# Reordering the passage from graph aggregation to expert tiles in a fused graph-and-expert layer

**Profile.** How to read it: one execution, slowest core, us unless ns; L and a number is a source line. 1 busy time by engine, 2 the same in 40 slices (tenths; PEclk the granted TensorE clock), 3 DMA queues, 4 the chain that set the end, 5 groups by cost and what they waited for, 6 DMA issues and landing times.

```text
span 543.4 us, 15788 instructions
## 1 busy us (share of the span) xinstructions
PE 492.1 (91%) x4314; PEld 451.1 (83%) x4315; DVE 349.5 (64%) x1522; ACT 265.1 (49%) x801; POOL 266.3 (49%) x299
## 2 busy tenths in 40 slices
PE   3799999999999999676889999999999999999950
PEld 1378798989898889576888999999999999999940
DVE  3166787878787858884668455554455446777745
ACT  1214464645555654344354555555555555555530
POOL 2000007575747573651367777777644554545440
PEclk9989999999999999787899999999999999999995
DMA  8996568788786842257387888879777789999738
GB/s 333 426 329 227 216 241 269 267 277 289 263 286 219 313 157 63 79 144 235 102 215 184 237 226 225 225 197 281 215 214 213 221 274 286 298 299 298 258 130 326
DMA packets 70952, 129.79 MB, mean 239 GB/s; under 512 B 10496, under 2 KB 38400, under 8 KB 66688
## 3 DMA queue, kind: packets, MB, share of 16 engines
q1 hardware_dynamic: 61168, 107.68, 63.1%
q0 software_dynamic: 8448, 17.45, 8.9%
q10 hardware_dynamic: 1296, 4.19, 2.0%
HBM read 98.21 MB, written 22.69 MB: 223 GB/s over the span
## 4 chain that ended last, share of the span: by engine, by line
PE 79%; DVE 9%; issue 4%; DMA 3%; SPq 2%; ACT 1%; DVEq 1%; POOL 0%; POOLq 0%
PE bank L675 20%; PE bank L687 20%; PE bank L578 19%; PE bank L565 8%; PE bank L545 5%; PE bank L665 3%; PE bank L519 2%; PE bank L511 1%; DMA adj_sb<-expert_out 1%; DMA adj_sb<-routed 1%; DVE adj_sb L1253 1%; SPq L333 1%; SPq L344 1%; DMA b_router_sb<-in_b_router 1%; DMA expert_out<-adj_sb 0%
## 5 line engine op out<-in xcount | busy, mean ns | idle before, releaser
L462 POOL DMA_INDIRECT routed<-payload,slot x128 | 131.1, 1024 | 145.8 <-DVE slot L1054 103.4
L484 POOL DMA_INDIRECT expert_out<-adj_sb x136 | 131.1, 964 | 113.4 <-ACT adj_sb L831 93.3
L675 PE MATMUL bank<-w_sb,adj_sb 128*128 x1088 | 146.4, 278 | 4.5 <-issue 1.7
L687 PE MATMUL bank<-adj_sb 128*128 128x128 f32 x1088 | 145.7, 277 | 0.0
L578 PEld LDWEIGHTS bank<-proj_sb,adj_sb 128*128 128x128 f32 x1024 | 127.5, 196 | 18.6 <-DVE proj_sb L969 3.4
L675 PEld LDWEIGHTS bank<-w_sb,adj_sb 128*128 128x128 f32 x1088 | 133.2, 193 | 7.3 <-issue 6.8
L687 PEld LDWEIGHTS bank<-adj_sb 128*128 128x128 f32 x1088 | 134.3, 194 | 0.0
L578 PE MATMUL bank<-proj_sb,adj_sb 128*128 128x128 f32 x1024 | 130.1, 280 | 3.2 <-DVE proj_sb L969 3.2
L831 ACT ACTIVATE adj_sb<-adj_sb 128x128 f32<-128x128 f32 x136 | 54.6, 402 | 123.5 <-DVE adj_sb L1242 121.5
L1253 DVE TENSOR_SCALAR adj_sb<-bank,adj_sb 128x128 f32<-128x128 f32 x272 | 82.8, 346 | 46.6 <-PE bank L687 42.9
L837 ACT ACTIVATE adj_sb<-bank,adj_sb 128x128 f32<-128x128 f32 x272 | 82.5, 353 | 0.9 <-PE bank L687 0.9
(11 more groups left out here) (122 smaller groups left out, 375.5 us busy)
## 6 DMA issues: line engine op xcount, KB each, us to landing
adj_sb<-in_w1b_t SPq DMA_DIRECT2D x136, 258.0 KB
adj_sb<-in_adj_t SPq DMA_DIRECT2D x32, 1024.0 KB, 6.9
adj_sb<-routed SPq DMA_DIRECT2D x136, 65.0 KB
adj_sb<-expert_out SPq DMA_DIRECT2D x14, 512.0 KB
x<-in_x SPq DMA_DIRECT2D x8, 512.0 KB, 8.3
x_t_sb<-in_x_t SPq DMA_DIRECT2D x8, 512.0 KB, 5.2
x<-z_sb SPq DMA_DIRECT2D x8, 512.0 KB, 3.5
payload<-payload SPq DMA_DIRECT2D x8, 512.0 KB, 7.0
```

Source lines behind the costliest of these rows:

```text
L462: pool.indirect_dma_start(routed[:, :], bass.IndirectOffsetOnAxis(ap=slot[:, par, k, t:t + 1], axis=0), payload[:, par, k, t, :], None).th ...
L484: pool.indirect_dma_start(expert_out[:, :], bass.IndirectOffsetOnAxis(ap=dest[:, s:s + 1], axis=0), y_out[:, s, :], None).then_inc(returne ...
L675: m = pe.matmul(bank[6 + (c + 1) % 2][:, 0:D], h_t[:, (c + 1) % 2, j * P:(j + 1) * P], w2_sb[:, cols(col + j * D, D)], start=(j == 0), sto ...
L687: m = pe.matmul(bank[2 * ((c + 1) % 2) + half][:, j * P:(j + 1) * P], w1[:, (c + 1) % R, n * P:(n + 1) * P], rt_t[:, (c + 1) % 2, :], star ...
```

**Starting point.**

- time, median of 3 runs: 546.84 us (544.54 to 548.67)
- profiled execution, its own time: 545.13 us
- its span: 543.4 us
- TensorE busy over the span: 492.1 us (91%)
- VectorE busy over the span: 349.5 us (64%)
- 200 to 240 us: TensorE busy, granted clock: 34.63 of 40 us, 0.87
- 240 to 260 us: TensorE busy, granted clock: 11.65 of 20 us, 0.78
- 380 to 420 us: TensorE busy, VectorE busy, granted clock: 40.00 and 19.96 of 40 us, 1.00
- ScalarE's copy of a turned tile, mean of 136: 274 ns

**Reference program.**

```python
x = x + gnn(layernorm(x), adj)          # x: 8 x 1024 x 128, adj: 8 x 1024 x 1024
x = x + ffn(layernorm(x))

def gnn(x, adj):
    norm = (adj.sum(-1) + 1e-6) ** -0.5
    f_hom = (adj @ ((x @ theta) * norm)) * norm
    gate = sigmoid(x @ W_t + b_t)
    return elu(gate * f_hom + (1 - gate) * (x @ W_h))

def ffn(x):                              # 8 experts, hidden 512, top 2 of each row
    s = x @ Wg.T + bg
    p, e = softmax and indices of the two largest scores
    return sum over the two of p * (relu(x @ W1[e].T + b1[e]) @ W2[e].T + b2[e])
```

**Patch.**

- The tile loads of turn 0 are issued ahead of the copies that belong to batches 6 and 7: the sync queue no longer waits for batch 6's second norm before them. That copy of payload rows goes to ScalarE's queue.
- b2 gets a buffer of its own and is loaded at the start.
- The first table is computed in pieces early in the step of batch 6 instead of late in it and in the step of batch 7.
- The step of batch 7 has functions of its own on TensorE, ScalarE and VectorE (`last_step`) with another order, and turns the first tile before its last two blocks.
- The tail of batch 7 and the second table (now 14 pieces instead of 8) are cut so that one piece stands behind each of tiles 0 to 35; the first 40 tiles are written out, not looped.
- All turned tiles use one bank (4) with a wait for the copy before; bank 5 serves batch 7's transposes, router and ranks. The hidden layer's banks swap between even and odd tiles.

```diff
-        b2_sb = in_adj(1, NE * D)
+        b2_sb = sb("b2_sb", [P, NE * D])
...
+        last_ps = bank[5]
+        last_gate_ps = last_ps[:, 0:T * NE]
+        last_rank_ps, last_total_ps = last_ps[:, 128:128 + T * NE], last_ps[:, 256:256 + NE]
...
-            for c in range(R + 1):
-                tile_step(0, c)
-                beside(c)
-            ends = [1, *cuts, TURNS - 1]
+            for tau in range(BESIDE * R + 1):
+                tile_step(max(0, (tau - 1) // R), tau - R * max(0, (tau - 1) // R))
...
             sp.dma_start(w2_sb[:, :], w2_t).then_inc(s_wexp, 16)
+            sp.dma_start(b2_sb[:, :], b2).then_inc(s_bias, 16)
...
-            step(B - 1, 1, nxt2=False, nxt3=False)
...
             sp.wait_ge(adj_used, QT * (B - 1))
             load_turn(0)
-            sp.wait_ge(adj_used, QT * B)
-            sp.dma_start(b2_sb, b2).then_inc(s_bias, 16)
+            keep(B - 2, 0)
+            load_turn(1)
             keep(B - 1, 1)
-            load_turn(1)
-            copy_rows(B - 1, 1)
             with sp.Fori(2, FULL_TURNS - 2) as i:
                 load_turn(i)
...
+            def last_step(b, par, tile_step):
+
+                aggregate(b, par, 0, range(0, 7))
+                turn_x1(b - 1, 1 - par, range(2))
+                aggregate(b, par, 0, range(7, T))
+                router(b - 1)
+                aggregate(b, par, 1, range(0, 6))
+                ranks(b - 1)
+                pe.wait_ge(tables_ready, 1)
+                pe.wait_ge(s_wexp, 16)
+                tile_step(-1, R - 2)
+                aggregate(b, par, 1, range(6, T))
+
...
-                    pe.transpose(bank[4 + c % 2][:, 0:P], rt[:, s, 0:D], ident[:, :]).then_inc(rt_turned, 1)
+                    if not known or t >= 1:
+                        pe.wait_ge(rt_t_ready, t)
+                    pe.transpose(bank[4][:, 0:P], rt[:, s, 0:D], ident[:, :]).then_inc(rt_turned, 1)
...
-                            m = pe.matmul(bank[2 * ((c + 1) % 2) + half][:, j * P:(j + 1) * P],
+                            m = pe.matmul(bank[2 * (c % 2) + half][:, j * P:(j + 1) * P],
...
+            def beside(tau):
+
+
+                if tau == 3:
+                    pe.wait_ge(proj_read, T * B)
+                    turn_x1(B - 1, 1, range(0, 1), [last_ps])
+                if tau == 8:
+                    pe.wait_ge(x1_t_ready, 2 * B - 1)
+                    turn_x1(B - 1, 1, range(1, 2), [None, last_ps])
+                if tau == 10:
+                    router(B - 1, last_gate_ps)
+                if tau == 18:
+                    ranks(B - 1, last_rank_ps, last_total_ps)
+
+            last_step(B - 1, 1, tile_step)
+            run_tiles(pe, tile_step, -1, beside, (FULL_TURNS,), lambda i: pe.wait_ge(tables_ready, 2))
 
...
+            def last_step(b, par, r):
+
+                hom_evac(b - 1, 1 - par, r - 1 + par, 1)
+                elu_exp(b - 1, 1 - par, 1)
+                gate(b, par)
+                turned_evac(b - 1)
+                hom_evac(b, par, r, 0)
+                second_norm(b - 1, 1 - par, r - 1 + par, range(0, HALF))
+                prob_exp(b - 1)
+                second_norm(b - 1, 1 - par, r - 1 + par, range(HALF, T))
+                copy_rows(b - 1, 1 - par)
+                elu_exp(b, par, 0)
+                hom_evac(b, par, r, 1)
+
...
+            def beside(tau):
+
+                if tau == 3:
+                    negated(B - 1, 1, 1)
+                if tau == 4:
+                    negated_exp(B - 1, 1)
+                if tau == 5:
+                    turned_evac(B - 1, [last_ps], range(0, 1))
+                if tau == 9:
+                    turned_evac(B - 1, [None, last_ps], range(1, 2))
+                if 12 <= tau < 14 or 15 <= tau < 21:
+                    t = tau - 12 if tau < 14 else tau - 13
+                    second_norm(B - 1, 1, B // 2 - 1, range(t, t + 1))
+                if tau == 14:
                     prob_exp(B - 1)
-                if 4 <= c < 8:
-                    second_norm(B - 1, 1, B // 2 - 1, range(2 * c - 8, 2 * c - 6))
+                if tau == 21:
+                    copy_rows(B - 1, 1)
...
+            def last_step(b, par, r):
+
+                combine(b - 1, 1 - par, 1)
                 gate_bias(b, par)
+                residual(b - 1, 1 - par, 1)
+                row_stats(b - 1, 1 - par, range(HALF, T))
+                inverse_roots(b, par, range(VAR_X1, VAR_X1 + 1))
+                top_two(b - 1, 1 - par)
+                choose(b - 1, 1 - par, r - 1 + par)
+                combine(b, par, 0)
+                place_rows(b - 1, 1 - par)
+                residual(b, par, 0)
+
...
+                def first_table(parts):
+                    if not nxt2:
+                        full_table(parts)
+
+                gate_bias(b, par)
                 if prev:
                     combine(b - 1, 1 - par, 1)
+                    first_table(range(0, 2))
                     residual(b - 1, 1 - par, 1)
                     row_stats(b - 1, 1 - par, range(HALF, T))
+                first_table(range(2, 5))
                 if nxt2:
                     x_stats(b + 2, par, r + 1)
-                if nxt:
-                    degree_rows(b + 1)
-                else:
-                    full_table(range(6, 8))
-                inverse_roots(b, par, range(DEG if nxt else VAR_X1, VAR_X1 + 1 if prev else VAR_X1))
-                if nxt:
-                    scale_f_hom(b + 1, 1 - par, 0)
+                degree_rows(b + 1)
+                first_table(range(5, 7))
+                inverse_roots(b, par, range(DEG, VAR_X1 + 1 if prev else VAR_X1))
+                scale_f_hom(b + 1, 1 - par, 0)
                 combine(b, par, 0)
                 if prev:
                     top_two(b - 1, 1 - par)
                 residual(b, par, 0)
+                first_table(range(7, 8))
                 if prev:
                     choose(b - 1, 1 - par, r - 1 + par)
-                if nxt:
-                    scale_f_hom(b + 1, 1 - par, 1)
-                if nxt and not nxt2:
-                    full_table(range(0, 6))
+                scale_f_hom(b + 1, 1 - par, 1)
                 row_stats(b, par, range(0, HALF))
                 if prev:
...
+            def beside(tau):
+
+
+                b, r = B - 1, B // 2 - 1
+                if 0 <= tau < 3:
+                    combine(b, 1, 1, range(tau, tau + 1))
+                if 3 <= tau < 5:
+                    row_stats(b, 1, range(0, HALF), range(tau - 3, tau - 2))
+                if 5 <= tau < 7:
+                    residual(b, 1, 1, range(tau - 5, tau - 4))
+                if 7 <= tau < 9:
+                    row_stats(b, 1, range(HALF, T), range(tau - 7, tau - 6))
+                if 8 <= tau < 12:
+                    last_roots = range(VAR_X1, VAR_X1 + 1)
+                    inverse_roots(B, 0, last_roots, parts=range(tau - 8, tau - 7) if tau < 11 else range(3, 5))
+                if tau == 12:
+                    router_scores(b, 1, last_gate_ps)
+                if tau == 13:
+                    top_scores(b)
+                if 14 <= tau < 17:
+                    fresh()
+                    top_experts([range(0, 2), range(2, 5), range(5, T)][tau - 14])
+                if tau == 17:
+                    choose_experts(b)
+                if tau == 18:
+                    choose_ids(b, 1, r)
+                if tau == 20:
+                    place_rows(b, 1, last_rank_ps, last_total_ps)
+                if 22 <= tau < 22 + REST_PARTS:
+                    rest_table(tau - 22)
 
```

More of the change, by code:

```diff
@@ L62, in build @@
     C_TURN = TURNS - B0
+    BESIDE = 5
     ROW = D + 2
@@ L361, in load_y @@
             def load_y(b, par):
+                if isinstance(b, int) and b == 0:
+                    sp.wait_ge(adj_used, QT * B)
                 if not isinstance(b, int) or b >= 2:
@@ L512, in turn_x1, with router, ranks @@
                     m.then_inc(turned, 1)
-            def router(b):
+            def router(b, to=gate_ps):
                 pe.wait_ge(x1_t_ready, 2 * (b + 1))
                 for t in range(T):
-                    m = pe.matmul(gate_ps[:, t * NE:(t + 1) * NE], x1_t[:, t * P:(t + 1) * P], wg_sb,
+                    m = pe.matmul(to[:, t * NE:(t + 1) * NE], x1_t[:, t * P:(t + 1) * P], wg_sb,
                                   start=True, stop=True)
                 m.then_inc(gated, 1)
-            def ranks(b):
+            def ranks(b, rank_ps=rank_ps, total_ps=total_ps):
                 pe.wait_ge(picked_ready, b + 1)
@@ L584, in aggregate, with step @@
                         m.then_inc(hom_ready, 1)
-            def step(b, par, r, prev=True, nxt=True):
+            def last_step(b, par, tile_step):
[9 more added lines that the diff above has]
+                aggregate(b, par, 1, range(6, T))
+            def step(b, par, r, prev=True):
                 def projected_next(*tiles):
-                    if nxt:
```

(163 more changed lines are left out.)

98 lines of the change are left out of this document (45 added, 53 removed).

**Outcome.** Change in run time: -3.2%.

The kernel after takes 529.68 us (median, 529.27 to 530.21) beside 546.5 us for the kernel before in the same comparison: ratio 0.9679, 95% interval 0.9654 to 0.9704, or 16.8 us less. Its profiled span is 527.7 us beside 543.4.

A forecast was written before the change was run, and what follows sets the result against it. TensorE was taken to bound the kernel, with three waits in the passage to remove. The nineteenth tile 21 to 22 us sooner, less 1 us for a fuller batch-6 step, takes 20.8 off 546.84: 526.0 us, range 520 to 533.

The forecast's parts named there:

- VectorE's room in the tiles beside which the second table is computed: Expert tiles up to the nineteenth: VectorE's pieces of 0.6 to 1.3 us just fill what a tile leaves, costing 2 to 3 us.
- three places of the passage: TensorE waits 4.7 us for batch 6's residual, 3.5 for first tile rows, 4.2 ahead of batch 7's transposes; all three removed.
- Waits and clock ahead of the first tile: Last aggregation ends at about 231 to 232 us instead of 240.0; first hidden layer comes at about 234.
- 2 to 3 us stay idle: Ahead of the first hidden layer: ScalarE still evacuates the last half before the first transposed tile, leaving 2 to 3 us idle.
- the tile loads began: Sync queue: tile loads start behind batch 6's aggregation rather than behind the second norm, some 20 us sooner.
- The slow clock: TensorE behind the wait for batch 6's residual: it runs slowly there, and about 4 us of this is saved.
- The nineteenth tile: Nineteenth tile's hidden layer on TensorE: at about 275 us instead of 296.65, 21 to 22 us sooner.
- The rest is unchanged: Everything behind the nineteenth tile: takes as long as before, so the 21 to 22 us gained there stay.
- 34 + 4 and 2 to 3: First to nineteenth tile: 18 x 1.90 = 34 us, 4 for batch 7's transposes, router and ranks, 2 to 3 for VectorE.
- a fuller batch-6 step: Step of batch 6: made fuller by the change, for which 1 us is taken off the gain.
- The way to end slower: Turned tiles in one bank: ScalarE's 0.27 us copy enters all 136 tiles, 37 us back, 563 us; slower given 0.03.

**Why the prediction was right, and which of its terms was off.**

The forecast was 526.0 us (520 to 533), and the kernel took 529.68: 16.8 us faster than before, where 20.8 were forecast. The direction, the range and most of the mechanism held; one term, VectorE's room in the tiles beside which the second table is computed, was mis-sized.

**The main cause of the gain.** TensorE stood still at three places of the passage (4.7, 3.5 and 4.2 us), and the change frees them by moving what it waited for: the first table off VectorE's road to batch 6's residual, the tile loads ahead of batch 6's copies, b2 to the start. With the first two undone and b2 behind the loads, the kernel takes 542.59 us instead of 529.68: these moves are worth 12.9 us (12.7 by the ratios 0.9912 and 0.9679, each to the kernel before as measured beside it, of 546.5 us). What still separates 542.59 us from the kernel before beside it (548.35) is 5.8 us, about the price of b2, whose stop did not come back there. One at a time the moves are not additive: with the table alone put back late it took 536.26 us, with the loads alone 533.18 (530.28 to 535.69), with b2 alone 529.63, no more than the kernel after. b2 has a price where it lands behind the moment at which the first bias add could begin. In the kernel before it is issued at 247.57 us and lands 5.4 us later, and the add stands idle for 4.36 us; given early to that kernel, and nothing else, it brings 6.1 us (542.21 beside 548.35). Issued behind the loads of the kernel after, it has 8.1 us and costs nothing.

**Waits and clock ahead of the first tile: held.** The forecast was that the last aggregation ends 8 to 9 us sooner, that 2 to 3 us stay idle since ScalarE empties the last half first, and that the first hidden layer comes at about 234 us. The aggregation ended 9.8 us sooner (230.2 us), and the first hidden layer came at 232.27, after 1.9 us of idling behind ScalarE's copy; the tile loads began 25.2 us sooner (214.21 instead of 239.40), where some 20 were forecast. The slow clock, forecast at about 4 us, was counted nearly rightly. In the kernel before, behind the 4.66 us wait for batch 6's residual, the granted clock was 0.50 (1.2 GHz) while the router took 3.58 us; without the wait it was 1.00 (2.4 GHz) and the router took 1.92. The 56 aggregation matmuls behind that router took 8.26 us, and as many ahead of the wait 6.50. The two differences, 1.66 and 1.76 us, are 3.4 us together. When a wait was put back the slowness came back with it: behind 2.79 us of waiting for tile rows, 16 matmul instructions of the aggregation took 3.62 us instead of 1.95, again at 0.50. The Trainium skill, "TensorE: Matmul & The Clock Gate", Part 1, says that the clock gate has two states, with an effective clock of 1.2 and 2.4 GHz; the factor of nearly two between these pairs agrees.

**The nineteenth tile: held.** About 275 us was forecast, 272.77 measured, 23.9 us sooner than before.

**"The rest is unchanged": wrong, by 8.3 us.** The forecast counted 2 to 3 us for VectorE up to the nineteenth tile, since its pieces just fill what a tile leaves it, and nothing behind that tile. Up to there the count held: from the first tile to the nineteenth it takes 40.5 us, where 34 + 4 and 2 to 3 were counted. But the second table, which the kernel before computes ahead of the nineteenth tile, now lies beside tiles 22 to 35, and the tiles behind its pieces take 2.0 to 2.8 us each: 8.3 of the 23.9 us are lost between tiles 18 and 38, 7.2 of them from tile 22 on. By busy time VectorE would have room (19.96 of 40 us busy in the settled stage), but busy time does not hold the register read of the table. VectorE does a result step for each tile (a copy, this read, the bias add) and a hidden step (two operations on the hidden layer). In the kernel before, the read stands directly behind the hidden step and runs while VectorE still works on it: from copy to bias add it takes 0.30 us in most of these tiles. In the kernel after, a piece of the table stands between them; it ends with a wait for its own last operation, so the read begins when VectorE is empty, and copy to bias add takes 0.81 us. So halving the pieces (1.21 to 0.68 us) and moving them behind the hidden step left a tile at 2.25 us, 2.28 before. With nothing changed but the place of these pieces, ahead of the hidden step as in the kernel before, VectorE's tile took 1.73 us and the kernel 523.74 us, 5.9 less than the change as it was made (5.4 by the ratios 0.9581 and 0.9679). The Trainium skill, "Advanced Engine Details and Errata", Sequencer Loop, says that engine instructions are pushed into a queue, while a control instruction starts executing in the sequencer's microcode (ucode), and that other engine instructions can be read and queued meanwhile. The trace agrees so far as it shows the read's 0.17 and 0.19 us steps behind the copy on VectorE's sequencer, and not on its engine.

That the time still came within 3.7 us of the forecast is in part luck. The 8.3 us that were not counted are offset by 2.2 us at the nineteenth tile, which came sooner than the forecast, and by 1 us that was allowed for a fuller batch-6 step and did not show: the last aggregation's first matmuls begin at 211.47 us, 211.72 before.

**The cutting itself gained nothing net.** The kernel before with b2 given early has no stop for b2 and its first hidden layer at 244.0 us. The kernel after with table, loads and b2 late starts its tiles at the same 244.0 us; its new order and cut tail won 7.7 us by the nineteenth tile, ahead of which the other had computed its second table, and had given them back by the thirty-ninth (542.59 and 542.21 us). The order of the last step, the swap of the hidden layer's banks and the cutting were not run apart. Whether the tail of batch 7 gains from the same swap as the second table was not run.

**The way to end slower.** The forecast's way to end slower was that one bank for turned tiles puts ScalarE's 0.27 us copy into every one of 136 tiles, 37 us in all. It did not happen: from tile 40 to 60 the kernel after takes 39.2 us, the kernel before 39.3. In the tiles of the second table TensorE does wait for that copy, but at the end of a chain that VectorE's lateness begins: with the table's pieces ahead of the hidden step, and the bank still single, these waits are gone.

**What to carry to other kernels.**

Read an engine's room between two steps from the start times of its instructions, not from its busy time: a register read, a wait and its issue are in the first and not in the second. Compare two kernels at a point by which both have done the same work: about 4.6 of the 23.9 us at the nineteenth tile were only the cost of a table that one of them had still to compute. Work that ends in a wait for itself goes where no register read follows it directly; ahead of two queued operations the same pieces cost 5.9 us less than behind them. And count gates that open one behind the other together, not by the sum of their waits: a late operand may cost 6.1 us in one order and nothing in another.

**What was not expected of the hardware.**

Reading one register from a table leaves VectorE idle for 0.66 us behind a piece that waits for itself (copy to bias add 0.81 us; in the tiles of the second table the idling is mostly 0.65 to 0.77 us, at most 1.11). Directly behind the hidden step's two operations, copy to add is 0.30 us in most of the second table's tiles of the kernel before; in two of the eight it is 0.91 and 0.71 us, and the reason stays open. Behind a piece that ends without a wait the add follows at once. Two tiles of the kernel after, with pieces of the same 0.68 us, show it; the first piece ends with a wait for itself, the second without:

```profile
245.57 0.68 DVE L1053 SCALAR_TENSOR_TENSOR z_sb<-z_sb,neg_sb 128x512 f32<-128x512 f32 x1
246.28 0.15 DVE L1331 COPY adj_sb<-adj_sb 128x1 int32<-128x1 int32 x1
247.09 0.29 DVE L1338 TENSOR_TENSOR adj_sb<-bank,b_sb 128x128 f32<-128x128 f32 x1 [0.65 <-issue]
...
247.82 0.68 DVE L1055 SCALAR_TENSOR_TENSOR z_sb<-z_sb,x 128x512 f32<-128x512 f32 x1
248.41 0.15 DVE L1331 COPY adj_sb<-adj_sb 128x1 int32<-128x1 int32 x1
248.48 0.28 DVE L1338 TENSOR_TENSOR adj_sb<-bank,b_sb 128x128 f32<-128x128 f32 x1
```

In the kernel with the three moves undone a tile shows the same: 253.57 for the copy, 253.64 for the add.
